# The place of the norm-weight requests in SyncE's list for the experts of a mixture layer

### Which function is being tuned?

```python
def _bitlinear(x, w, nw):
    xn = _rmsnorm(x, nw, BIT_EPS)
    xq = _act_quant(xn)          # 127 / max|xn| per row, rounded
    wq = _weight_quant(w)        # ternary, scale from mean|w|
    return xq @ wq

def _mlp(x, wg, wd, ng, nd):     # Ng, Nd: norm weights of each expert
    y = _bitlinear(x, wg, ng)
    g, u = jnp.split(y, 2, axis=-1)
    return _bitlinear(jax.nn.silu(g) * u, wd, nd)
...
xg = xpad[dispatch]              # E = 8 experts, C = 384 tokens each
out = jax.vmap(_mlp)(xg, Wg, Wd, Ng, Nd)
routed = zeros.at[dispatch.reshape(-1)].add(wslot[..., None] * out)
```

### Which lines change?

SyncE's loop runs over the iterations `r` from -2 on. At each it asks for `Ng[r + 4]` and `Nd[r + 3]` first (from the third expert's on), then, at `r = -2`, loads the late sets 5 to 7, then stores expert `r`. The explicit wait for the first `gained` goes, as `gain_of_up(2)` has the same wait. What is transferred stays the same, and the other engines' lists are not touched.

```diff
                 gain_of_down(0)
                 gain_of_down(1)
-                sp.wait_ge(gained, ST)
-                for m in range(sets.FRONT, sets.N - 1):
-                    sets.sp_load(sp, m)
-                for e in range(E):
-                    if live(e + 2):
-                        gain_of_up(e + 2)
-                        gain_of_down(e + 2)
-                    store(e)
-                    if e == 1:
+                for r in range(-2, E):
+                    if r + 4 < E:
+                        gain_of_up(r + 4)
+                    if 2 <= r + 3 < E:
+                        gain_of_down(r + 3)
+                    if r == -2:
+                        for m in range(sets.FRONT, sets.N - 1):
+                            sets.sp_load(sp, m)
+                    if live(r):
+                        store(r)
+                    if r == 1:
                         sets.sp_load(sp, sets.N - 1)
-                    if e == 5:
+                    if r == 5:
                         sp.wait_ge(decoded, dec.GATE_UP_STEPS)
```

### What does the profiler show before the change?

One profiled execution on the slowest core, in us unless ns is written; L12 is line 12 of the kernel. 1 busy time (PEld: TensorE's weight loads), 2 busy tenths in 40 slices (PEclk: granted clock), 3 DMA queues, 4 the chain that ended last, 5 costly groups with the idle time before them and its releaser, 6 DMA issues.

```text
span 1257.2 us, 13428 instructions
## 1 busy us (share of the span) xinstructions
PE 951.1 (76%) x4522; PEld 495.2 (39%) x4572; DVE 821.0 (65%) x1507; ACT 574.1 (46%) x946; POOL 301.3 (24%) x288
## 2 busy tenths in 40 slices
PE   6922533531332489998998999999899899989997
PEld 6921211210121244443453444444345344444443
DVE  5698746585569867767768776785876766753111
ACT  0047655542444474355545546545544542642220
POOL 2006622210130213312321331331232133121220
PEclk9999776775665699999999999999999999999999
DMA  9964442323211101120020002002001000100000
GB/s 335 386 138 148 159 134 63 101 92 137 85 52 49 33 18 33 45 78 13 1 84 17 1 26 76 1 13 80 9 1 51 17 1 26 43 0 26 9 1 34
DMA packets 50388, 82.28 MB, mean 65 GB/s; under 512 B 13909, under 2 KB 15061, under 8 KB 50320
## 3 DMA queue, kind: packets, MB, share of 16 engines
q1 hardware_dynamic: 42512, 68.78, 16.4%
q0 software_dynamic: 7808, 12.64, 3.6%
HBM read 77.15 MB, written 14.71 MB: 73 GB/s over the span
## 4 chain that ended last, share of the span: by engine, by line
PE 27%; DVE 21%; ACT 15%; issue 11%; POOL 1%; DMA 1%; SPq 0%; DVEq 0%; ACTq 0%; POOLq 0%
PE psum L1566 5%; PE psum L1564 5%; PE psum L1565 5%; DVE hidden L1185 4%; PE psum L1548 3%; PE psum L1549 3%; PE psum L1551 3%; ACT L1393 2%; PE psum L1584 2%; DVE sum_v L1144 2%; ACT silu L1393 2%; DVE kt L1152 2%; ACT inverse L1378 2%; DVE shared_u L1202 1%; ACT L1378 1%
## 5 line engine op out<-in xcount | busy, mean ns | idle before, releaser
L1548 PE MATMUL psum<-xh,w_gu_h 128*128 128x512 f16 x704 | 273.1, 388 | 38.9 <-DVE hidden L1185 35.6
L1549 PE MATMUL psum<-xlo,w_gu_h 128*128 128x512 f16 x704 | 273.0, 388 | 0.0
L1084 POOL TENSOR_TENSOR hidden_l<-hidden,hidden_h 128x512 f16<-128x512 f32 x88 | 108.9, 1237 | 399.2 <-ACT hidden_h L1397 399.2
L1551 PE MATMUL psum<-xh,w_gu_l 128*128 128x512 f16 x704 | 184.2, 385 | 0.0
L1185 DVE SCALAR_TENSOR_TENSOR hidden<-psum,kd,silu 128x512 f32<-128x512 f32 x88 | 65.5, 745 | 153.6 <-ACT silu L1393 153.6
L1397 ACT ACTIVATE hidden_h<-hidden 128x512 f16<-128x512 f32 x88 | 55.4, 630 | 199.4 <-DVE hidden L1185 199.4
L1566 PE MATMUL psum<-w_d,hidden_l 128*128 128x512 f16 x352 | 133.4, 379 | 1.5
L1564 PE MATMUL psum<-w_d,hidden_h 128*128 128x512 f16 x352 | 133.4, 379 | 0.0
L1565 PE MATMUL psum<-w_d,hidden_h 128*128 128x512 bf16 x323 | 122.4, 379 | 0.0
L1548 PEld LDWEIGHTS psum<-xh,w_gu_h 128*128 128x128 f16 x704 | 69.7, 99 | 130.4 <-DVE hidden L1185 46.8
L1551 PEld LDWEIGHTS psum<-xh,w_gu_l 128*128 128x128 bf16 x704 | 70.2, 100 | 87.7 <-issue 8.0
(11 more groups left out here) (293 smaller groups left out, 1674.0 us busy)
## 6 DMA issues: line engine op xcount, KB each, us to landing
arena<-in_x SPq DMA_DIRECT2D x8, 1024.0 KB, 14.7
arena<-in_xT SPq DMA_DIRECT2D x8, 1024.0 KB, 14.6
x_ring<-in_x SPq DMA_DIRECT2D x8, 1024.0 KB, 5.9
vT<-in_ctx SPq DMA_DIRECT2D x32, 256.0 KB, 2.7
out<-hidden SPq DMA_DIRECT2D x32, 256.0 KB, 2.0
slot_rows<-arena SPq DMA_DIRECT2D x8, 768.0 KB, 4.4
w_d<-in_Wd SPq DMA_DIRECT2D x6, 512.0 KB, 13.5
w_d<-in_Wg SPq DMA_DIRECT2D x2, 1024.0 KB, 10.3
```

The lines of the kernel that those rows point to most:

```text
L1084: pool.tensor_tensor(hl[:, j, :], h[:, j % 2, :], hh[:, j, :], ALU.subtract).then_inc(hl_ready, 1)
L1548: pe.matmul(bank(2 * b + n), p.w_gu_h[:, k, a], xh[:, k, :], start=(k == 0), stop=False)
L1549: pe.matmul(bank(2 * b + n), p.w_gu_h[:, k, a], xlo[:, k, :], start=False, stop=False)
L1551: mm = pe.matmul(bank(2 * b + n), p.w_gu_l[:, k, a], xh[:, k, :], start=False, stop=(k == KH - 1))
```

### How long did it take before?

| | |
|---|---|
| time, median of 3 runs | 1259.22 us (1256.64 to 1259.94) |
| profiled execution | 1258.92 us |
| its span | 1257.2 us |
| PE busy | 951.1 us (76%) |
| DVE busy | 821.0 us (65%) |
| ACT busy | 574.1 us (46%) |
| POOL busy | 301.3 us (24%) |
| DMA | 82.28 MB, mean 65 GB/s |

### What was expected?

VectorE's decoding was taken to end the experts' stage; of 44.0 us idle, 28.8 us come back, 27.5 us after ScalarE's signs, so 1259.2 - 27.5 = 1231.7 us. Predicted: 1231.5 us, range 1221 to 1243.

### What happened to the run time?

Faster: a run takes 2.4% less time than it did.

| | before | after |
|---|---|---|
| time, median | 1258.25 us (4 runs) | 1227.95 us (4 runs, 1226.66 to 1228.91) |
| ratio, 95% interval | | 0.9758 (0.9741 to 0.9776) |
| span of the profiled execution | 1257.2 us | 1226.1 us |
| second part begins (SyncE's first load of `x_ring`) | 301.45 us | 271.29 us |
| VectorE idle ahead of the input gain, released by "issue" | 44.0 us, 5 waits | none |

What follows compares the result with a forecast made beforehand.

Steps and rivals of the forecast that it cites:

- The cause: Experts' stage, ahead of VectorE's input gain: five waits, 44.0 us, for norm weights SyncE requests only behind a store.
- hang on their buffers alone: SyncE's new requests: each waits only for the buffer's previous user, two experts earlier, so weights arrive an iteration ahead.
- Not all of the 44.0 us comes back; 3.8 us of each long wait turn into a wait for ScalarE's silu.: VectorE's hidden product, experts' stage: 3.8 us off each of four long waits, the last counted in full, leaving 28.8 us.
- ScalarE's signs of the late sets may keep another 1 or 2 us.: ScalarE's list, experts' stage: signs ahead of its rounding may keep 1 or 2 us, so the gain is 27.5 us.
- VectorE's decoding ends the stage, so what it gains the end gains.: End of the experts' stage: VectorE's gain of 27.5 us passes to the whole kernel, 1259.2 to 1231.7 us.
- The way to the other side: SyncE's list, experts' stage: late sets arrive late or stores hold the next iterations, 1264 us; chance of slower 0.03.

### Why was the prediction right, and where its sum was off?

**The cause.** VectorE waited for norm weights that SyncE asked for only when they were due: behind an earlier expert's store, 5.1 to 5.7 us ahead of the input gain that read them and 9.6 us in the one iteration where another load stood between. Asking earlier removed all five waits, 44.0 us, and the kernel took 1227.95 us, where it had taken 1258.25. This is shown and not only argued. With the Ng request alone moved, by one iteration, the kernel took 1224.88 us and the wait was gone; with everything else of the change and Ng left late it took 1258.06 us (ratio 1.0002) and 44.8 us of the wait stood. The transfer itself is no faster: 6.6 us from issue to landing before, 6.5 after. It is hidden. The new requests do not hang on their buffers alone, as the prediction had it: two of them left 3.3 and 1.6 us after VectorE had freed the buffer, still behind a store, which cost nothing 28 us and more ahead of their use.

The Trainium skill, in "DMA: Bandwidth & Descriptors", section "Anatomy of one DMA — SWDGE (gpsimd) path", says that a wait on a semaphore is served by the issuing sequencer before the DMA goes out. The trace agrees: SyncE's request for Ng left at 204.31 us, 0.42 us behind the store that had waited for ScalarE, although its buffer had been free since VectorE's gain two experts earlier. The same page of the Trainium skill, in "Rules for kernel authors", advises to issue a DMA early and wait for it late; the Ng request alone moved is that, and it measured 1224.88 us.

**"Not all of the 44.0 us comes back; 3.8 us of each long wait turn into a wait for ScalarE's silu."** Right in kind, and too flat in size. VectorE's wait for ScalarE's silu rose from 2.0 to 11.1 us, and a new one for ScalarE's squares (the sums of the next norm) holds 3.4 us: 44.0 - 9.1 - 3.4 = 31.5 us, and the second part began 30.2 us earlier. The five iterations, each counted from the first small operation that VectorE does in it (its factors) to that of the next, became shorter by 5.8, 11.8, 5.6, 2.9 and 3.8 us, together 29.8. By the prediction it was 4.1, 11.4, 5.3, 4.2 and 3.8, together 28.8. What stayed of the four long waits was 2.1, 3.4, 3.5 and 5.1 us, not 3.8 each; one iteration's end of silu was taken for all, and the first three gave back 1.7, 0.4 and 0.3 us more than reckoned. These 2.4 us are most of what the forecast gain of 27.5 us was short of the 30 us measured.

**"ScalarE's signs of the late sets may keep another 1 or 2 us."** (The signs turn the late sets into ternary weights.) No row stood behind this term, and it came out in one iteration alone: in the fourth, signs of 3.0 us stood ahead of the squares, VectorE waited 2.6 us for these, and the iteration gave back 2.9 us, 1.3 less than the 4.2 reckoned from the silu. That this is just the 1.3 us that had been taken off is luck. Another 1.0 us of the difference between 1231.5 and 1227.95 is the kernel before, 1259.22 us in the runs at hand then and 1258.25 with one run more.

**"VectorE's decoding ends the stage, so what it gains the end gains."** Right: 29.8 us by the fifth iteration, 30.2 at the start of the second part, which itself took 955.8 us before and 954.8 after.

**The way to the other side, late sets and stores held up by the new waits ahead of them,** did not show. SyncE's waits for free buffers, 44.2 and 9.5 us, do stand ahead of the stores now, but each ends before the rows of its store are ready, by 6.4 us or more: the store of expert 0 went out at 152.72 us, before at 152.78. The first load of the late sets went out at 113.84 us, before at 113.73.

**What the prediction did not part** was the longest wait, 15.2 us. There the request also stood behind 1.5 MB of set 8. With set 8 alone put behind that request the wait fell to 9.8 us and the kernel to 1253.94 us (ratio 0.9964, 0.9950 to 0.9979). The other 26 us or so of the 30 come from the lateness of the five requests, together with what the store ahead of each adds to its transfer, which no run parts. Of the two requests of the changed kernel's loop that left behind neither a store nor a set, one landed after 3.5 us and one, with the late sets right behind it, after 4.9; those right behind a store alone took 5.0 to 5.6 us in the two kernels.

**What holds the iterations now** is mixed. With most of ScalarE's sums of the late sets left out, VectorE's wait for the silu fell from 11.1 to 5.7 us. At most 3.8 us of that are put down to ScalarE's list: in one iteration TensorE's up product also ran at a higher granted clock and was 1.6 us shorter, and that the sums caused this is not shown. What was left of the wait followed the up product.

### What carries over to other kernels?

On a list that is served in order, a prefetch behind an item that waits for the end of the current iteration is no prefetch. Look for a wait named "issue" whose engine starts one transfer time after a request, and ask whether that request waits for its own buffer or for its neighbour on the list. One iteration of lead was enough here; and of the idle time removed, count only what lies ahead of the next input that is needed, for each iteration by its own rows: one iteration's figure taken for four gave 3.8 us, where 2.1, 3.4, 3.5 and 5.1 us were measured.

### What did the runs show of the hardware?

A 256 KB request that went out right behind 1.5 MB of another load on the same list reached its reader 9.6 us after its issue (177.59 to 187.17); ahead of that load it took 6.8 us (173.28 to 180.11), and in the iteration after, 5.3 us (204.31 to 209.59). Issued with no store and no load next to it, one such request landed after 3.5 us (138.28 in the changed kernel).

The same up product of TensorE took 4.4 us in a stretch where the granted clock was 0.61, a mix of its two levels (1.2 and 2.4 GHz), and 2.75 us in others at 1.00, the upper level. How busy ScalarE was beside it does not tell the two apart. It was busy all the time in a stretch of 1.00 of the kernel before (175.7 to 178.5 us) and in one of 0.62 an iteration later (204.0 to 208.5), and with most of its sums left out one stretch ran at 1.00 (184.6 to 187.4) and another at 0.66 (169.6 to 173.8). Nor does what TensorE did just before: ahead of the stretch of 1.00 in the kernel before and ahead of one of 0.61 in the changed kernel (186.3 to 190.7) it ran its down product at 0.50, the lower level (167.9 to 170.5 and 178.5 to 181.0), then transposes at 0.50 and 0.52, and then stood idle for more than 2 us, where the clock rose to 0.92 and 1.00 in the mean. What parts the two stays open.
